# A gated attention layer with routed experts: shared FFN and experts in one program, shared down projection last

## The chip, the core and the metric

One NeuronCore of a Trainium2 chip runs the whole kernel. The metric is device microseconds of one execution. The engines are TensorE (PE in the rows; PEld its weight loads), VectorE (DVE), ScalarE (ACT), GpSimd (POOL) and SyncE (SP, which here only issues DMAs). Each works through its own instruction stream in order and waits on semaphores.

## The reference

```python
x = x + jnp.tanh(g_xattn[0]) * xattn(layernorm(x), ctx_2048, ...)   # 8 x 112 tokens, width 512
x = x + jnp.tanh(g_ffn[0]) * ffn(layernorm(x), ...)

def ffn(x, ...):                                # T = 896 tokens, E = 8 experts, 2 chosen, INTER = 352
    scores = sigmoid(X @ gate_w.T)
    _, idx = top_k(scores + router_bias, 2)
    w = scores at idx, divided by their sum     # gate_full: (T, E)
    y = (silu(X @ W1[e]) * (X @ W3[e])) @ W2[e]
    out = sum over e of y[e] * gate_full[:, e]
    shared = (silu(X @ sw1.T) * (X @ sw3.T)) @ sw2.T      # 704 hidden channels
    return out + shared
```

Everything is float32 in and out.

## The kernel before

The kernel is written without a scheduler: each stage is a Python function that opens a block with one instruction stream per engine, and the order on an engine is the order in the source. At the end of a block all engines meet. The stages are `self_projections`, `attention`, `out_projection`, `shared_pair` and `experts`; the change touches the last three.

Precision comes from splitting each float32 operand in two fp32r tiles, hi (a copy) and lo (the operand minus hi). `mm3` multiplies hi by hi, hi by lo and lo by hi, so each product is three matmuls. Usually ScalarE makes hi and VectorE lo.

`out_projection` (L1041) goes over 7 tiles of 128 tokens: 48 matmuls with the output weights, the residual `x1`, a layernorm whose rows go to DRAM (`x2_rows`), and a turned copy in `x2h`, `x2l` (the transpose, line L1225, waits for VectorE's `x2t_lo` of the tile before).

`shared_pair` (L1248) computes the shared FFN. The hidden channels come in 6 groups j (five of 128, one of 64), the tokens in two halves s of 448; n = 2j + s counts them. For each n TensorE does 24 matmuls (12 in the last group), ScalarE a silu (L1393), VectorE the product (L1505), GpSimd its hi and lo (L1352, L1354). Between these stand the router's steps: logits after group 0, their transpose after group 1, picking and counting (L1536, L1537 on TensorE) after group 2, a chain of small VectorE operations that place pairs and experts after groups 3 and 4. Then GpSimd scatters token and weight of each chosen pair to a slot table in DRAM (14 scatters, L1359), SyncE reads the table back (L1318), VectorE makes the token indices (L1512) and GpSimd gathers the first two tiles of rows (L1026). Meanwhile TensorE does the shared down projection, 7 tiles of 18 matmuls, and VectorE adds each to `x1` (L1508).

`experts` (L1577) walks 21 blocks of up to 128 slots, each block one expert. `block_at` lets even and odd blocks walk two halves of the slot list, so that a block two later often has the same expert; then the gather of its weights loads nothing. Weight buffers, row buffers and PSUM banks alternate by parity. In pass i TensorE does the first half of the up projection of block i, turns block i-1's hidden rows (`u_turn`), does the second half, turns the rows of block i+1 (`x_turn`) and does the down projection of block i-1 (`outputs`). ScalarE and VectorE split weights for the next block; half of the down weights' lo is GpSimd's. At the end, the results of all blocks are in DRAM (`expert_rows`), and for each token tile GpSimd gathers its two rows (`y_back`, L1672), VectorE adds them, scales by the gate, adds `x1`, and SyncE stores.

The few lines that matter for GpSimd's place in the loop:

```python
if i + 2 < NBLK:
    load_up(i + 2)
    pool.wait_ge(xt, i + 1)
    gather_rows(nc, xg[par][:], scratch["x2"], routed, i + 2).then_inc(x_in[par], 16)
pool.wait_ge(down_hi, 2 * i + 2)
cols = down_cols(1)
nc.gpsimd.tensor_tensor(wdl[par][:, cols], raw_down(par)[:, cols], f32(wdh[par][:, cols]), ALU.subtract).then_inc(down_lo2, 1)
if i + 2 < NBLK:
    load_down(i + 2)
```

Filler matmuls (`keep_busy`) stand at the borders of stages, to keep TensorE's clock up.

## Time and profile before

| | us |
|---|---|
| median of 3 runs (965.17 to 968.94) | 965.78 |
| the profiled execution | 969.9 |
| its span, first to last instruction | 968.1 |

| engine | busy, share of the span |
|---|---|
| TensorE | 864.4 us, 89% |
| VectorE | 610.5 us, 63% |
| ScalarE | 466.4 us, 48% |
| GpSimd | 448.2 us, 46% |

The mean granted clock of TensorE is 0.969 of 2.4 GHz. The profile's page gives busy time by engine and by slice, the chain of work that ended last, and the costliest groups of instructions; the trace answers for any stretch, tile or engine with single instructions and with what ended each wait. An average over the span mixes stages that have different limits, so the stretches are to be read one by one.

### The profile page before, as it was taken

The page shows a single profiled execution, that of the slowest core. Times are in us where ns is not written, and L with a number is a line of the kernel's source. Part 1 is how long each engine was busy: PE and PEld are TensorE (multiplying, and loading weights), DVE is VectorE, ACT ScalarE, POOL GpSimd, SP SyncE. Part 2 cuts the span into 40 slices and gives each one's busy share as a digit, 9 for nine tenths or more (in the row PEclk, how much of TensorE's full clock was granted, in tenths as well). Part 3 has the DMA queues.
Part 4 walks back from the last instruction along what each step waited for, and adds up shares of the span by engine and source line. Part 5 has one row for each costly group of instructions (what it writes and reads, how often), then busy time and mean ns, then how long its engine had stood idle before and what let it go on. Part 6 is the DMA issues. An engine that isn't in the chain of part 4 may idle for free. (4 is left out here: it accounts for less than half of the span.)

```text
span 968.1 us, 12983 instructions
## 1 busy us (share of the span) xinstructions
PE 864.4 (89%) x4341; PEld 726.0 (75%) x4341; DVE 610.5 (63%) x1185; ACT 466.4 (48%) x835; POOL 448.2 (46%) x488
## 2 busy tenths in 40 slices
PE   4999997899999999999999878998989798999860
PEld 3778885688888888888888766877977587888740
DVE  5887844576767666777768553442451487988744
ACT  2542242466666666666667542202210376788640
POOL 2657743335353535353523100003646376887825
PEclk9999999999999999999999998999999999999985
DMA  6144456121212121212001375442020414222327
GB/s 252 55 160 146 148 192 149 49 68 51 77 51 77 52 77 52 77 52 77 20 20 29 105 237 142 131 169 73 1 93 1 126 53 149 66 77 77 114 81 225
DMA packets 73410, 93.22 MB, mean 96 GB/s; under 512 B 34256, under 2 KB 49280, under 8 KB 71168
## 3 DMA queue, kind: packets, MB, share of 16 engines
q1 hardware_dynamic: 62912, 72.36, 23.9%
q0 software_dynamic: 9424, 18.18, 6.3%
q10 hardware_dynamic: 1008, 1.84, 0.5%
q8 instruction: 36, 0.59, 0.3%
q14 instruction: 30, 0.25, 0.1%
HBM read 102.61 MB, written 27.62 MB: 135 GB/s over the span
## 5 line engine op out<-in xcount | busy, mean ns | idle before, releaser
L741 POOL TENSOR_SCALAR probs<-probs,row_inv 112x487 f32<-112x487 f32 x128 | 86.7, 690 | 171.9 <-DVE row_inv L871 171.9
L807 ACT ACTIVATE probs<-bank,neg_bias,rq 112x487 f32<-112x487 f32 x128 | 97.1, 759 | 41.7 <-DVE neg_bias L887 39.5
L1738 DVE TENSOR_TENSOR expert_up_lo<-expert_raw,expert_up_hi 128x1408 fp32r<-128x1408 f32 x42 | 82.0, 1955 | 27.7 <-ACT expert_up_hi L1682 27.7
L784 ACT ACTIVATE p_t_hi<-bank 125x448 fp32r<-125x448 f32 x128 | 69.8, 545 | 50.7 <-PE bank L962 50.7
L861 DVE TENSOR_TENSOR p_t_lo<-bank,p_t_hi 125x448 fp32r<-125x448 f32 x128 | 79.4, 621 | 17.7 <-ACT p_t_hi L784 15.1
L878 DVE CUSTOM_DVE_ANT_0 bank<-bank,mask 112x487 f32<-112x487 f32 x128 | 85.0, 664 | 4.3 <-PE bank L184 4.3
L182 PE MATMUL bank<-wctx_hi,ctx_t_hi 128*125 128x512 f32 x192 | 79.6, 415 | 1.0 <-DVE k_tok L829 0.7
L962 PEld LDWEIGHTS bank<-ident,probs 112*125 112x125 f32 x512 | 75.7, 188 | 5.9
L183 PE MATMUL bank<-wctx_lo,ctx_t_hi 128*125 128x512 f32 x192 | 76.3, 397 | 0.0
L184 PE MATMUL bank<-wctx_hi,ctx_t_lo 128*125 128x512 f32 x192 | 76.3, 397 | 0.0
L962 PE MATMUL bank<-ident,probs 112*125 112x112 f32 x512 | 75.2, 269 | 0.0
L182 PE MATMUL bank<-w_hi,xt_hi 128*128 128x512 f32 x168 | 68.5, 408 | 5.9 <-DVE w_lo L426 5.4
L183 PE MATMUL bank<-w_lo,xt_hi 128*128 128x512 f32 x168 | 67.4, 401 | 0.0
L184 PE MATMUL bank<-w_hi,xt_lo 128*128 128x512 f32 x168 | 67.3, 401 | 0.0
L1682 ACT ACTIVATE expert_up_hi<-expert_raw 128x1408 fp32r<-128x1408 f32 x42 | 57.9, 1381 | 16.2 <-DMA expert_raw<-in_wup,weight_index 16.2
L182 PE MATMUL bank<-expert_up_hi,xg_t_hi 128*128 128x352 f32 x168 | 57.9, 345 | 3.7 <-DVE xg_t_lo L1747 2.5
L333 POOL TENSOR_TENSOR q_out<-rope_a,rope_b 128x512 f32<-128x512 f32 x35 | 44.9, 1296 | 33.0 <-DVE rope_b L500 20.5
L182 PE MATMUL bank<-k_t_hi,q_t_hi 128*112 128x488 f32 x128 | 54.4, 425 | 4.4 <-DVE q_t_lo L857 1.9
L182 PE MATMUL bank<-p_t_hi,v_tok_hi 125*128 125x448 f32 x128 | 50.7, 396 | 5.3 <-DVE p_t_lo L861 4.1
L183 PE MATMUL bank<-expert_up_lo,xg_t_hi 128*128 128x352 f32 x168 | 55.0, 327 | 0.0
L184 PE MATMUL bank<-expert_up_hi,xg_t_lo 128*128 128x352 f32 x168 | 54.9, 327 | 0.0
L182 PE MATMUL bank<-wo_hi,o_hi 128*128 128x512 f32 x112 | 46.3, 414 | 8.0 <-DVE o_lo L1176 4.9
(229 smaller groups left out, 2332.0 us busy)
## 6 DMA issues: line engine op xcount, KB each, us to landing
wraw<-in_wqkv SPq DMA_DIRECT2D x8, 1024.0 KB, 5.5
q_roped<-q_out SPq DMA_DIRECT2D x28, 256.0 KB, 2.0
q_tok<-q_roped SPq DMA_DIRECT2D x8, 896.0 KB, 5.7
attn_t<-o_t SPq DMA_DIRECT2D x32, 224.0 KB, 2.4
ctx_raw<-in_ctxt SPq DMA_DIRECT2D x8, 750.0 KB, 4.7
expert_rows<-y_rows SPq DMA_DIRECT2D x21, 256.0 KB, 2.1
expert_raw<-attn_t SPq DMA_DIRECT2D x3, 1024.0 KB, 6.1
up_raw<-in_sw SPq DMA_DIRECT2D x5, 512.0 KB, 7.0
```

Of the source, the lines that this page charges most:

```text
L182: nc.tensor.matmul(out, wh, xh, start=start, stop=False)
L183: nc.tensor.matmul(out, wh, xl, start=False, stop=False)
L184: return nc.tensor.matmul(out, wl, xh, start=False, stop=stop)
L333: nc.gpsimd.tensor_tensor(qo[buf][:], ra[buf][:], rb[buf][:], ALU.add).then_inc(roped, 1)
L741: nc.gpsimd.tensor_scalar(p[:, 0:NKEY], p[:, 0:NKEY], ri[:, col:col + 1], 1.0, ALU.mult, ALU.mult).then_inc(normed, 1)
L784: nc.scalar.activation(pT[g % 2][0][:, :, h * L:(h + 1) * L], pbank[h % 2][0:CR, 0:NKT * L].rearrange("r (t l) -> r t l", t=NKT), ACT.Copy ...
L807: nc.scalar.activation(Pm[(g % 2) * REP + h][:, 0:NKEY], sbank[h % 2][0:L, 0:NKEY], ACT.Exp, bias=nb[:, col:col + 1], scale=c["rq"][:, bas ...
L861: nc.vector.tensor_tensor(pT[g % 2][1][:, :, h * L:(h + 1) * L], pbank[h % 2][0:CR, 0:NKT * L].rearrange("r (t l) -> r t l", t=NKT), f32(p ...
L878: nc.vector.tensor_tensor_reduce(out=scores, in0=scores, in1=mask[:], scale=1.0, scalar=MASKED, op0=ALU.add, op1=ALU.max, accum_out=mx[:, ...
L962: mm = nc.tensor.transpose(pbank[h % 2][0:CR, t * L:(t + 1) * L], p[:, t * CR:(t + 1) * CR], c["ident"][0:L, 0:L])
L1682: nc.scalar.activation(wuh[i % 2][:, up_cols(p)], raw[i % 2][:, up_cols(p)], ACT.Copy).then_inc(up_hi, 1)
L1738: V.tensor_tensor(wul[i % 2][:, cols], raw[i % 2][:, cols], f32(wuh[i % 2][:, cols]), ALU.subtract).then_inc(up_lo, 1)
```

## The change

`shared_pair` and `experts` become one function and one block, `shared_and_experts`. Its parts:

- The logits are made inside `out_projection`, tile by tile one step behind the transpose, as true float32 matmuls with the turned rows as weights and the 8 gate columns as the moving side, into one PSUM bank. The last tile's stand at the head of the new block. The small constants load earlier, from SyncE's queue in `out_projection`. The split of the gate weights, the copy of the logits and their transpose are gone.
- The router's chain stands earlier and in pieces between the halves. The slots of first choices are scattered before those of second choices.
- VectorE writes the shared product to `hidden` (float32, kept); GpSimd no longer splits it. The shared down weights are loaded in the new block, and split by ScalarE and VectorE.
- Expert weights for blocks 0 and 1 are gathered, and block 0's split, within the shared part. Rows have four buffers (`NXG`) and are asked for ahead of the weights. VectorE does both halves of the down weights' lo.
- The shared down projection comes last: tile 0 before the last expert output, tiles 1 to 6 after it, in banks 1 and 3, from splits (`hh`, `hl`) that lie in the experts' up weight buffers. The last sum adds the pair of rows, then the bank, then scales.
- The filler matmuls of the two old stages are gone.

```diff
@@ out_projection, TensorE
                     x2t(n - 2, par)
+                    if n >= 3:
+                        pe.wait_ge(tl, n - 2)
+                        pe.wait_ge(routed["small_in"], SMALL_LOADS * 16)
+                        logits(nc, lbank, x2h, x2l, routed["gate_w"], n - 3)
...
+def logits(nc, bank, x2h, x2l, gate_w, t):
+
+    cols = slice(t * 128, (t + 1) * 128)
+    parts = [(m, kt) for m in (x2h, x2l) for kt in range(KT)]
+    for n, (m, kt) in enumerate(parts):
+        mm = nc.tensor.matmul(bank[:, t * E:(t + 1) * E], f32(m[:, kt, cols]), gate_w[:, kt, :], start=n == 0, stop=n == len(parts) - 1)
+    return mm
@@ GpSimd
+                scatter(0)
+                pool.wait_ge(wset, 1)
+                load_expert_up(0)
+                scatter(1)
+                load_expert_down(0)
+                pool.wait_ge(dlo, 1)
+                load_expert_up(1)
...
+                load_rows(0)
+                load_rows(1)
+                pool.wait_ge(h_done, 2 * NJ)
+                nc.gpsimd.memset(u[:, INTER:], 0.0).then_inc(padded, 1)
+                load_rows(2)
+                load_rows(3)
+                for i in range(2, NBLK):
+                    if i + 2 < NBLK:
+                        load_rows(i + 2)
+                    load_expert_up(i)
+                    load_expert_down(i - 1)
...
-                    pool.wait_ge(down_hi, 2 * i + 2)
-                    cols = down_cols(1)
-                    nc.gpsimd.tensor_tensor(wdl[par][:, cols], raw_down(par)[:, cols], f32(wdh[par][:, cols]), ALU.subtract).then_inc(down_lo2, 1)
@@ ScalarE
+                split(0)
+                split(1)
+                act.wait_ge(lgt, 1)
+                nc.scalar.activation(sc[:], lb[:, 0:NTT * E].rearrange("l (b e) -> l b e", b=NTT), ACT.Sigmoid).then_inc(sigm, 1)
+                act.wait_ge(down_raw_in, 32)
+                nc.scalar.activation(dh[:, 0:NFT, :], draw[:, 0:NFT, :], ACT.Copy).then_inc(dhi, 1)
...
+                shared_hi(0)
                 y_copy(NBLK - 2)
                 u_hi(NBLK - 1)
+                shared_hi(1)
+                shared_hi(2)
                 y_copy(NBLK - 1)
+                for t in range(3, NTT):
+                    shared_hi(t)
@@ VectorE
+                        down_rest(i - 1, 0)
+                        down_rest(i - 1, 1)
...
+                def output(t):
+                    dve.wait_ge(d_done, t + 1)
+                    dve.wait_ge(pair_added, t + 1)
+                    V.tensor_tensor(yg[1][t], db[t % 2][:], yg[0][t], ALU.add).then_inc(summed, 1)
+                    dve.wait_ge(summed, t + 1)
+                    if t >= 2:
+                        dve.wait_ge(oout[t % 2], 16 * (t // 2))
+                    V.scalar_tensor_tensor(out=ob[t % 2], in0=yg[1][t], scalar=c["tanhg"][:, 1:2],
+                                           in1=x1[:, t, :], op0=ALU.mult, op1=ALU.add).then_inc(oset, 1)
...
+                shared_lo(0)
+                u_lo(NBLK - 1)
+                shared_lo(1)
+                shared_lo(2)
+                for t in range(3, NTT):
+                    shared_lo(t)
+                for t in range(NTT):
+                    add_pairs(t)
+                    output(t)
@@ TensorE
+                def shared_down(t):
+                    if t >= 2:
+                        pe.wait_ge(summed, t - 1)
+                    pe.wait_ge(slo, t + 1)
...
                 u_turn(NBLK - 1)
+                pe.wait_ge(dlo, 1)
+                shared_down(0)
                 outputs(NBLK - 1)
+                for t in range(1, NTT):
+                    shared_down(t)
```

GpSimd in the expert loop, one pass before. A semaphore is shown by the name of the first one that had its number, so `tanh_s` here is the turned rows' `xt`.

```order
L1019 DMA expert_raw<-in_wdown,weight_index 128x1536 [waits expert_down_los2,expert_down_los]
L1019 DMA expert_raw<-in_wup,weight_index 128x2816 [waits expert_up_los]
L1026 DMA x_rows<-x_rows,token_index 128x512 [waits tanh_s]
L1663 TENSOR_TENSOR expert_down_lo<-expert_raw,expert_down_hi 128x768 [waits expert_down_his]
L1019 DMA expert_raw<-in_wdown,weight_index 128x1536 [waits expert_down_los2,expert_down_los]
```

The same engine and place now:

```order
L1038 DMA x_rows<-x_rows,token_index 128x512 [waits x_turned]
L1031 DMA expert_raw<-in_wup,weight_index 128x2816 [waits expert_up_los]
L1031 DMA expert_raw<-in_wdown,weight_index 128x1536 [waits expert_down_los]
L1038 DMA x_rows<-x_rows,token_index 128x512 [waits x_turned]
L1031 DMA expert_raw<-in_wup,weight_index 128x2816 [waits expert_up_los]
```

The subtraction has left GpSimd, and the gather of rows stands ahead of both gathers of weights.

VectorE in the same loop before, one pass (`k_ss` and `k_r` are semaphores of the turned hidden rows, `rows_stored0`, `rows_stored1` those of the silu and of the up matmuls, `q_r` that of the rows' hi):

```order
L1743 TENSOR_TENSOR expert_down_lo<-expert_raw,expert_down_hi 128x768 [waits expert_down_his]
L1738 TENSOR_TENSOR expert_up_lo<-expert_raw,expert_up_hi 128x1408 [waits expert_up_his]
L1751 TENSOR_TENSOR hidden_t_lo<-bank,hidden_t_hi 128x384 [waits k_ss]
L1767 SCALAR_TENSOR_TENSOR hidden<-bank,slots,silu 128x352 [waits k_r,rows_stored1,rows_stored0]
L1747 TENSOR_TENSOR xg_t_lo<-bank,xg_t_hi 128x512 [waits q_r]
```

And now:

```order
L1650 TENSOR_TENSOR expert_down_lo<-expert_raw,expert_down_hi 128x768 [waits expert_down_his] x2
L1645 TENSOR_TENSOR expert_up_lo<-expert_raw,expert_up_hi 128x1408 [waits expert_up_his]
L1658 TENSOR_TENSOR hidden_t_lo<-bank,hidden_t_hi 128x384 [waits q_r]
L1724 SCALAR_TENSOR_TENSOR expert_hidden<-bank,slots,expert_silu 128x352 [waits tanh_s,h3_done,gate_silued]
L1654 TENSOR_TENSOR xg_t_lo<-bank,xg_t_hi 128x512 [waits xg_his]
```

The first row now stands for two operations of that size where it was one; the rest of the order is as it was.

TensorE at the end of the program before: the last turn and the last expert output.

```order
L1812 MATMUL bank<-ident,hidden 128x128 [waits roped,k_fin]
L1812 MATMUL bank<-ident,hidden 128x128 x2
L182 MATMUL bank<-expert_down_hi,hidden_t_hi 128x512 [waits expert_down_los2,mul_a,expert_down_los,roped]
L183 MATMUL bank<-expert_down_lo,hidden_t_hi 128x512
L184 MATMUL bank<-expert_down_hi,hidden_t_lo 128x512
...
L1627 UNCONDITIONAL_BRANCH
```

And now; `xt_los` is the semaphore of the shared splits (`slo`), `xt_psum` that of the sums (`summed`):

```order
L1776 MATMUL bank<-ident,expert_hidden 128x128 x2
L181 MATMUL bank<-down_hi,expert_up_hi 128x512 [waits xt_los,down_los]
...
L181 MATMUL bank<-expert_down_hi,hidden_t_hi 128x512 [waits rows_stored1,expert_down_los,q_ss]
...
L181 MATMUL bank<-down_hi,expert_up_hi 128x512 [waits xt_los]
...
L181 MATMUL bank<-down_hi,expert_up_hi 128x512 [waits xt_los,xt_psum]
...
L1369 UNCONDITIONAL_BRANCH
```

One tile of shared down matmuls stands between turn and output, and six behind the output; from the third tile on each waits for the sum of the tile two before it.

## Rows read from the trace of the kernel before

**Rows 1.** Stretches: start:end, us, then busy (x) of PE, PEld, DVE, ACT, POOL, clock, DMA.
```profile
656.45:764.86 108.41, 98.47 (x446) 82.12 (x447) 38.27 (x95) 20.05 (x27) 55.05 (x56) 0.98 0.16 46
764.86:930.49 165.63, 146.13 (x802) 129.70 (x803) 132.59 (x120) 119.64 (x158) 118.55 (x77) 0.96 0.31 98
930.49:938.80 8.31, 6.98 (x36) 5.55 (x34) 3.88 (x4) 3.30 (x6) 1.84 (x1) 1.00 0.09 34
938.80:968.10 29.30, 0.00 (x1) 0.00 (x0) 10.11 (x14) 0.60 (x1) 14.50 (x14) 0.57 0.62 197
```

**Rows 2.** Chain of waits, one pass of the loop and the end: start, us, what.
```profile
850.19 1.51 POOL expert_raw L1019
...
852.01 0.99 POOL expert_raw L1019
...
853.30 2.15 POOL x_rows L1026
...
855.48 1.87 POOL expert_down_lo L1663
...
959.93 4.27 DMA y_back<-expert_rows,slot_of
```

**Rows 3.** Waits: who for whom, us in total, times, longest.
```profile
ACT expert_up_hi L1682 <- DMA expert_raw<-in_wup,weight_index: 16.2, 7, 4.9
```

**Rows 4.** Weight subtractions: ns min/median/max; then two instructions that overlap: start, us.
```profile
L1738 DVE TENSOR_TENSOR expert_up_lo<-expert_raw,expert_up_hi x42: 1609/1618/3070, 763.1 to 924.6; 128x1408 fp32r<-128x1408 f32 x42
...
L1743 DVE TENSOR_TENSOR expert_down_lo<-expert_raw,expert_down_hi x21: 946/953/2595, 773.7 to 933.3; 128x768 fp32r<-128x768 f32 x21
...
818.55 1.63 DVE L1738 TENSOR_TENSOR expert_up_lo<-expert_raw,expert_up_hi 128x1408 fp32r<-128x1408 f32 x1 [0.71 <-ACT expert_up_hi L1682]
...
818.64 2.42 POOL L1019 DMA_INDIRECT expert_raw<-in_wdown,weight_index  x1 [1.61 <-DVE expert_down_lo L1743]
```

**Rows 5.** Timeline of ScalarE, two neighbouring silus of the loop.
```profile
818.64 0.47 ACT L1720 ACTIVATE silu<-bank 128x352 f32<-128x352 f32 x1
...
825.49 0.47 ACT L1720 ACTIVATE silu<-bank 128x352 f32<-128x352 f32 x1 [0.20 <-PE bank L184]
```

**Rows 6.** Timeline of ScalarE in the shared FFN, silu 1, idle before it.
```profile
669.05 0.54 ACT L1393 ACTIVATE wo_raw<-bank 128x448 f32<-128x448 f32 x1 [4.41 <-PE bank L184]
```

**Rows 7.** Timeline of weight loads: the two fp32 matmuls that count pairs.
```profile
695.84 0.39 PEld L1536 LDWEIGHTS bank<-chosen,before 128*128 128x128 f32 x2
696.15 0.30 PEld L1537 LDWEIGHTS bank<-chosen,ones 128*128 128x128 f32 x2
```

**Rows 8.** Output projection: a copy after its turn; all turns, busy, mean ns, idle.
```profile
648.68 0.60 ACT L1157 ACTIVATE x2t_hi<-bank 128x512 fp32r<-128x512 f32 x1 [10.78 <-PE bank L1225]
...
L1225 PE MATMUL bank<-ident,xn 128*128 128x128 f32 x28 | 4.3, 274 | 2.6 <-DVE x2t_lo L1204 2.6
```

**Rows 9.** Timeline of VectorE, one of seven additions of a shared down tile.
```profile
739.25 0.75 DVE L1508 SCALAR_TENSOR_TENSOR x<-bank,tanhg,x 128x512 f32<-128x512 f32 x1 [3.76 <-PE bank L184]
```

**Rows 10.** Scatters (busy, mean ns, idle); DMA issues and median us from issue to landing.
```profile
L1359 POOL DMA_INDIRECT slot_table<-payload,slot_of x14 | 13.7, 980 | 4.1 <-issue 4.1
...
slot_table<-payload,slot_of POOLq DMA_INDIRECT x14, 3.2
...
expert_raw<-in_wup,weight_index POOLq DMA_INDIRECT x2, 7.0
...
x_rows<-x_rows,token_index POOLq DMA_INDIRECT x2, 3.5
...
slots<-slot_table SPq DMA_DIRECT2D x1, 21.0 KB, 3.7
```

**Rows 11.** Timeline of TensorE after the gap at 921 us.
```profile
924.19 0.63 PE L183 MATMUL bank<-expert_down_lo,hidden_t_hi 128*128 128x512 f32 x1
924.62 0.63 PE L184 MATMUL bank<-expert_down_hi,hidden_t_lo 128*128 128x512 f32 x1
```

**Rows 12.** Timeline of VectorE, its first addition of two gathered rows.
```profile
946.56 0.69 DVE L1778 TENSOR_TENSOR y_sum<-y_back 128x512 f32<-128x512 f32 x1 [10.18 <-DMA y_back<-expert_rows,slot_of]
```

More of the change, by code:

```diff
@@ new lines, in _, with scatter @@
+                nc.gpsimd.memset(ones[:], 1.0).then_inc(cleared, 1)
+                pool.wait_ge(cleared, 3)
+                nc.gpsimd.memset(hidden[TAIL:, NFT, :], 0.0).then_inc(cleared, 1)
+                def scatter(i):
+                    pool.wait_ge(placed, i + 1)
+                    for t in range(NTT):
+                        nc.gpsimd.indirect_dma_start(scratch["slots"], bass.IndirectOffsetOnAxis(ap=slot[:, i, t:t + 1], axis=0),
+                                                     pay[:, i, t, :], None).then_inc(scattered[i], 16)
@@ L1506, in _ @@
[L1506 to L1512 removed]
+                        then(V.tensor_copy(pay[:, i, :, 0], routed["token"][:]))
@@ new lines, in place_pairs, with place_experts @@
+                        then(V.tensor_copy(slot[:, i, :], pos[:, i, :]))
+                        dve.sem_inc(placed, 1)
+                def place_experts():
+                    blk = routed["blk"]
+                    then(V.tensor_scalar(ex[:], blk[:], ends[:, 0:1], None, ALU.is_ge))
+                    for e in range(1, E - 1):
+                        then(V.scalar_tensor_tensor(out=ex[:], in0=blk[:], scalar=ends[:, e:e + 1], in1=ex[:], op0=ALU.is_ge, op1=ALU.add))
+                    then(V.tensor_scalar(wrow[:], ex[:], 128.0, routed["row"][:, 0:1], ALU.mult, ALU.add))
+                    then(V.tensor_tensor(held[:], ex[:, 2:], ex[:, :NBLK - 2], ALU.is_equal))
+                    then(V.scalar_tensor_tensor(out=wrow[:, 2:], in0=held[:], scalar=NO_LOAD, in1=wrow[:, 2:], op0=ALU.mult, op1=ALU.add))
+                    V.tensor_copy(widx[:], wrow[:]).then_inc(wset, 1)
```

744 lines of the change are left out of this document (326 added, 418 removed).

## The prediction

> **What bounds the kernel now.** I read the stretches first, then the chain of waits, then each stage's engines. The profiled execution spans 968.1 us and took 969.9 us. Up to 656.45 us (projections, attention, output projection) the change adds only the logits. The rest falls into four stretches [rows 1]: 108.4 us from the entry of the shared FFN to the first expert matmul, 165.6 us of expert blocks up to the last block's silu, 8.3 us to the last expert output, and 29.3 us in which TensorE does nothing. A TensorE of 89% over the span hides these: its last 29.3 us are idle, and in the expert stretch it is busy 146 of 165.6 us, partly at the lower clock.
>
> In the expert stretch the chain of waits runs through GpSimd alone: gather of down weights, gather of up weights, gather of token rows, half a subtraction, then again [rows 2]. From 850.19 to the subtraction at 855.48 with its 1.87, and 0.85 more to the next gather, one pass takes 8.0 us; its neighbours take 7.3. So GpSimd paces the loop, and weights arrive late as well: ScalarE waited 16.2 us in 7 waits for them [rows 3]. Where GpSimd had caught up, two silus stand 6.85 us apart [rows 5]; 21 blocks at the mean of this stretch take about 8.06 each.
>
> **The change part by part.** T is the entry of the shared FFN.
>
> Logits in the output projection. Steady, ScalarE's copy of a turned tile comes every 10.78 + 0.60 = 11.38 us, and TensorE's 48 matmuls and 4 turns fill all of it; its only waits at the turns are 2.6 us on the last two tiles [rows 8]. So what is put in its queue costs its full time. Each tile gets 8 fp32 matmuls with 8 moving columns. The nearest rows are the pair-counting matmuls: two loads per fp32 matmul, and the loads of the second matmul start 0.31 us after those of the first, with 0.30 us for its two [rows 7]; loads are spaced about 0.11 us. I take 0.21 us per matmul, 1.7 us per tile; at 0.16 it would be 1.3, and at twice the loads 3.4. Six tiles lie before T: three are fully exposed (5.1), the fourth fills 1.5 of those 2.6 us, the fifth costs 0.4 (its 1.7 displace the other 1.1 and some), the sixth 1.7. Sum **+7.2** (5 to 15). The seventh lies after T beside the 2.4 us in which the first weight split is made, so it costs nothing; were that cover gone, 1.7.
> The Trainium skill (FP8 and Floating Point Precision, TensorE Precision Notes) gives true fp32 as four passes. This trace shows two load-and-multiply pairs for each such matmul [rows 7]; by four separate loads the term would be some 15 us, an estimate from the page's count and this trace's spacing.
>
> Shared FFN, T to the first expert matmul. TensorE starts at T+2.4 as before. Two neighbouring silus are 4.41 + 0.54 = 4.95 us apart [rows 6], the pace of 24 matmuls; 10 such halves and two of 2.47 give 54.5, then 0.4 for counting pairs and 0.4 for turning the first rows: T+57.7. Gone are the seven down tiles (3.76 + 0.75 = 4.51 us from one addition to the next [rows 9], 31.6 in all), TensorE's wait while VectorE runs the router in one piece, the 5.0 us of logits between the halves, the program border (about 3) and the fill of the experts (from 760.3 to 764.86). Against this: ScalarE now copies the down weights before its first silu. The 1.4 MB should land near T+8, the copy of 2560 and 512 columns takes 2.9 us by the copy rate of 1408 columns in 1.38 us, so silu 0 ends near T+12.8 instead of T+8 and the third half waits 0.7 us. Router steps take 0.25 us each and sit between halves; each half's product is made 1 to 2 us before it is needed.
> The tight spot is the slot table. First half of the slots placed at T+24.2; GpSimd issues seven scatters at a pitch of 1.27 [rows 10], one weight gather, seven more: 20 us, plus what VectorE's subtractions hold up. A gather that starts inside a VectorE subtraction ends about 0.85 us after it: the subtraction from 818.55 ends at 820.18, the gather begun at 818.64 ends at 821.06, 2.42 us long instead of 1.0 [rows 4]. Five such subtractions (up to 2.9 us) cost about 4 us. Last scatter T+47.1, landed after 3.2, table after 3.7, row gather 3.5 [rows 10]: first rows at T+57.3, wanted at T+55.7. TensorE waits 1.6 us, and the chain behind (split, subtraction, last half) ends at **T+60.2** (57.7 to 68). In that range the top is one more lock per scatter. Before it was 108.4: **-48.2**.
>
> Expert loop. GpSimd loses its subtraction (1.86) and the 0.85 behind it; only three gathers remain, 1.0 to 2.4 us each, below 6 us in most passes. Rows are asked for 4 blocks ahead. VectorE gains a half subtraction of 0.95 us, but its 1408-column ones fall back from up to 3.07 to 1.61 us because no GpSimd arithmetic holds them [rows 4]; its sum is two at 1.53, two at 0.87, and 0.47, 0.49, 0.60: 6.4 us. ScalarE's sum stays 5.9. TensorE's own work is 6.75 us: 24 matmuls at 0.16, 9 at 0.232, seven turns. So TensorE becomes the bound, as in the block of 6.85 [rows 5]. I take 6.9 per block. Up weights are issued when their buffer is free instead of when GpSimd comes round: for the load at 802.16 that is some 6 us earlier, with 7.0 us to landing [rows 10] and about 6.9 us before ScalarE wants it; 2 us of the 16.2 remain. 2.2 for the first silu, 6.6 for the first block, 19 times 6.9, and 2: **141.9**, against 165.6: **-23.7** (-27 to -8).
>
> Last block. After its turn TensorE gets one shared down tile, 4.5 us, in place of a 1.3 us wait for `hidden_t_lo`: 8.3 becomes 11.3, **+3.0** (the split of that tile, a copy of 0.8 and a subtraction of 0.95, lies beside the outputs of block 19).
>
> End. E is the last expert output (938.80 before). Six down tiles follow it. Tile 1 runs at once. Tile 2 needs the bank of tile 0, and that is read only when the first pair of rows is back: before, VectorE's first addition stood at E+7.8 [rows 12]. The pair sum and the bank's addition add 1.45, two late gathers behind the shared splits 0.8: TensorE starts tile 2 at E+10.2, after 5.7 us of idling. Behind it gathers come every 2.54 us (two of 1.27), faster than tiles of 4.51, so nothing else waits: 5 tiles are 22.6. After the idle gap TensorE runs at the lower of its two levels, 1.2 GHz: the 512-column matmuls then stand 0.43 us apart instead of 0.23 [rows 11], for 9 to 15 matmuls after the gap near 921 us: +2.4 (0 to 4). The last addition, scaling and store take 3.9 as before, 0.2 the wake-up. **39.3** against 29.3: **+10.0** (7 to 14). The gathers that set the end before [rows 2], 14 of them and their landing, are now covered by matmuls.
>
> Sum: 968.1 + 7.2 - 48.2 - 23.7 + 3.0 + 10.0 = 916.4 us of span; with the 1.8 outside the span, 918.2. The median of the runs is 4.1 below the profiled execution's 969.9, so I forecast **914 us**.
>
> **Rivals.**
> *VectorE's subtractions lock GpSimd's gathers.* VectorE now runs four of them per block instead of three. If each of the three gathers is caught (2.4 us, the longest seen) with 0.3 between, a pass is 8.1 us and GpSimd stays the bound: 20 blocks at 8.0 instead of 6.9, +22, 936 us. For it: held gathers of 2.15 and 2.42 us [rows 2, 4]. Against: a pass with three of them has no subtraction left, and rows and weights have slack of blocks.
> [...]
> *Nothing waits.* The table is in time, the loop runs at 6.75, the logits cost 1.3 a tile: 2.5, 5 and 2 us less, and 2 less in the tail: 903 us. Against: TensorE's 6.75 leaves no room for any turn-around.
> *TensorE drops to 1.2 GHz in the loop.* Now it has no filler matmuls and small waits at each block. A block would take 24 x 0.293 + 9 x 0.43 + 1.2 = 12.1 instead of 6.9 us, +5.2; from the tenth such block the gain of 52 us is gone. All 20 give 1018 us. Against: the clock is 0.96 in this stretch [rows 1] with larger waits.
> *The change doesn't do what it says* (prefetching rows four ahead is undone because GpSimd's queue is in order): a late weight gather delays rows behind it. The price is that of late weights, at most the old 14 us: 928.
>
> **How the numbers follow.** Forecast 914 with its own range 906 to 926: 0.64. Nothing waits, 903: 0.10. GpSimd locked, 936: 0.13. In-order queue, 928: 0.09. Low clock over half of the loop, 970 and more: 0.02; the last 0.02 is spread between. The range 902 to 937 reaches into the second, third and fourth and leaves out some 0.1 to 0.2. A measurement of this kernel can tell about 0.5%, 5 us, from no change: faster 0.97, same 0.01, slower 0.02.
>
> **What would show it.** The output projection's tile pitch near 13.1; first expert matmul 60 us after T; silus 6.9 us apart and no GpSimd on the chain; one TensorE gap of 5 to 6 us after the second down tile, then 0.43 us spacing for a few us; matmuls to about 4 us before the end. A loop pace above 7.5, a gap of over 5 us before block 0, or a lower clock inside the loop would make it wrong.

## The result, and the profile after

| | before | after |
|---|---|---|
| median, us | 966.94 | 923.61 |
| range, runs | 965.17 to 968.94, 4 | 921.66 to 925.65, 4 |
| profiled execution, us | 969.9 | 925.2 |
| its span, us | 968.1 | 923.4 |

The ratio is 0.9546, with a 95% interval of 0.9518 to 0.9573: 43 us less, 9.6 us above the forecast of 914 and inside its own range of 906 to 926.

The page of the changed kernel, its busy times and the head of its chain of waits:

```profile
PE 860.7 (93%) x4405; PEld 729.0 (79%) x4405; DVE 613.5 (66%) x1216; ACT 472.5 (51%) x841; POOL 370.8 (40%) x436
...
PE 18%; DMA 4%; DVE 2%; POOL 2%; issue 1%; ACT 1%; POOLq 0%; DVEq 0%; SPq 0%
```

The last row gives shares of the span. In the kernel before GpSimd headed that chain with 11%, and TensorE had 1%.

The stretches of the changed kernel, with the columns of [rows 1]: from the first turned tile of the output projection to T, T to the first expert matmul, first to last silu of the experts, last silu to the last expert output, and the end:

```profile
599.10:661.30 62.20, 61.91 (x327) 52.67 (x326) 22.19 (x31) 9.69 (x11) 3.75 (x11) 0.97 0.32 102
661.30:730.40 69.10, 59.56 (x288) 54.80 (x289) 33.24 (x90) 20.11 (x25) 25.19 (x23) 0.93 0.35 102
732.60:871.70 139.10, 135.21 (x790) 123.14 (x789) 129.72 (x139) 118.72 (x157) 70.66 (x57) 1.00 0.34 110
871.70:884.20 12.50, 11.50 (x55) 9.06 (x54) 6.18 (x9) 5.50 (x9) 0.00 (x0) 1.00 0.07 28
884.20:923.40 39.20, 29.83 (x109) 21.01 (x107) 18.15 (x25) 3.53 (x5) 15.01 (x14) 0.91 0.47 148
```

In the loop TensorE is now busy 135.21 of 139.10 us, and GpSimd 70.66, where it had been busy 118.55 of 165.63 [rows 1]. Two stretches are still not TensorE's: 9.5 us of the second and 9.4 of the last. In the second, TensorE waits for its first token rows. The waits of the first expert rows' turn, and then parts of GpSimd's timeline ahead of it (start, us, instruction, idle before it and who ended that); the first row is the scatter that was held longest:

```profile
PE bank L1757 <- DMA x_rows<-x_rows,token_index: 9.1, 1, 9.1
```

```profile
697.87 3.67 POOL L1401 DMA_INDIRECT slot_table<-payload,slot_of  x1 [0.30 <-issue]
...
708.17 1.54 POOL L1401 DMA_INDIRECT slot_table<-payload,slot_of  x1 [0.30 <-issue]
710.02 1.04 POOL L1031 DMA_INDIRECT expert_raw<-in_wdown,weight_index  x1 [0.30 <-issue]
711.37 1.01 POOL L1031 DMA_INDIRECT expert_raw<-in_wup,weight_index  x1 [0.31 <-issue]
721.63 2.11 POOL L1038 DMA_INDIRECT x_rows<-x_rows,token_index  x1 [9.26 <-DVE token_index L1704]
```

The last scatter ends at 709.71, and the table is asked for at 711.28, amid two gathers of expert weights. The chain of waits of the same stretch gives the price of that load, and the issues between 705 and 725 us show what lay beside it (KB where known, median us to landing):

```profile
708.17 3.04 DMA slot_table<-payload,slot_of
...
711.28 9.35 DMA slots<-slot_table
...
721.63 4.44 DMA x_rows<-x_rows,token_index
```

```profile
slots<-slot_table SPq DMA_DIRECT2D x1, 21.0 KB, 9.4
expert_raw<-in_wdown,weight_index POOLq DMA_INDIRECT x1, 5.9
expert_raw<-in_wup,weight_index POOLq DMA_INDIRECT x1, 9.0
```

21 KB take 9.4 us, about as long as the larger gather beside them (9.0). The prediction had this load at 3.7. In the last stretch there is the gap that it did foresee, 5.4 us ahead of tile 2, with the lower clock behind it (0.43 us from matmul to matmul, as in [rows 11]):

```profile
894.06 0.79 PE L181 MATMUL bank<-down_hi,expert_up_hi 128*128 128x512 f32 x1 [5.40 <-DVE expert_raw L1671]
894.65 0.63 PE L182 MATMUL bank<-down_lo,expert_up_hi 128*128 128x512 f32 x1
895.08 0.63 PE L183 MATMUL bank<-down_hi,expert_up_lo 128*128 128x512 f32 x1
```

### The profile page after: what moved, and what is told of

Its sections match the earlier page's. It is cut to its first block and busy times, and to the rows that moved or that the text cites. A ratio compares the mean times of both kernels' runs of the same rounds, so it can differ in the third digit from the quotient of the medians.

```text
span 923.4 us, 13047 instructions
## 1 busy us (share of the span) xinstructions
PE 860.7 (93%) x4405; PEld 729.0 (79%) x4405; DVE 613.5 (66%) x1216; ACT 472.5 (51%) x841; POOL 370.8 (40%) x436
## 5 line engine op out<-in xcount | busy, mean ns | idle before, releaser
L783 ACT ACTIVATE p_t_hi<-bank 125x448 fp32r<-125x448 f32 x128 | 69.7, 545 | 50.7 <-PE bank L961 50.7
L1645 DVE TENSOR_TENSOR expert_up_lo<-expert_raw,expert_up_hi 128x1408 fp32r<-128x1408 f32 x42 | 67.9, 1616 | 3.6 <-ACT expert_up_hi L1465 3.6
L182 PE MATMUL bank<-w_lo,xt_hi 128*128 128x512 f32 x168 | 67.4, 401 | 0.0
L181 PE MATMUL bank<-p_t_hi,v_tok_hi 125*128 125x448 f32 x128 | 50.7, 396 | 5.4 <-DVE p_t_lo L860 4.1
L407 ACT ACTIVATE sq<-bank 128x512 f32<-128x512 f32 x35 | 20.8, 598 | 63.8 <-PE bank L183 45.6
```

The lines of the kernel that those rows point to most:

```text
L181: nc.tensor.matmul(out, wh, xh, start=start, stop=False)
L182: nc.tensor.matmul(out, wh, xl, start=False, stop=False)
L783: nc.scalar.activation(pT[g % 2][0][:, :, h * L:(h + 1) * L], pbank[h % 2][0:CR, 0:NKT * L].rearrange("r (t l) -> r t l", t=NKT), ACT.Copy ...
L1645: V.tensor_tensor(wul[i % 2][:, cols], raw[i % 2][:, cols], f32(wuh[i % 2][:, cols]), ALU.subtract).then_inc(eup_lo, 1)
```

## The experiments

Theory A: the slot table's load is slow because it shares the DMA engines with 2.2 MB of expert weights, asked for within 1.3 us of it. B: the loop got faster because GpSimd lost its half subtraction. C: the gap in the end is the PSUM bank of tile 0, which waits for the first gathered rows. D: the logits cost 1.8 us a tile, mostly exposed. All kernels start from the changed one, and an edit stands against it. This table is read from their profiled executions: the five stretches as above, but the second up to the first silu (71.3 us in the changed kernel) and the last two together.

| run | median (range), us | first turn to T | T to silu 0 | silu 0 to 20 | to the end |
|---|---|---|---|---|---|
| changed kernel | 923.61 (921.66 to 925.65) | 62.2 | 71.3 | 139.1 | 51.7 |
| e1_rows_first | 922.36 (921.05 to 924.58) | 60.7 | 67.4 | 139.1 | 51.8 |
| e8_weights_early | 923.35 (921.21 to 925.58) | 60.6 | 70.2 | 138.9 | 50.5 |
| e10_up_between_rows | 917.57 (913.99 to 919.78) | 60.7 | 61.9 | 136.5 | 50.8 |
| e4_seven_banks | 917.51 (916.72 to 920.28) | 60.6 | 70.2 | 138.3 | 43.7 |
| e12_both | 909.18 (906.48 to 911.46) | 62.2 | 62.3 | 136.6 | 43.7 |
| e3_rows_two_ahead | 924.53 (921.46 to 926.23) | 60.7 | 70.1 | 138.6 | 50.8 |
| e2_pool_sub | 949.21 (948.82 to 949.81) | 60.6 | 69.8 | 164.8 | 51.5 |
| e11_pool_memset | 934.16 (932.68 to 937.47) | 62.3 | 70.0 | 148.8 | 50.9 |
| e5_logits_head | 934.91 (932.38 to 937.97) | 53.2 | 89.9 | 138.6 | 50.7 |
| e14_fewer_fillers | 908.11 (905.67 to 913.53) | 60.8 | 64.0 | 137.2 | 43.7 |
| e15_logits_split | 909.26 (908.78 to 912.70) | 59.9 | 65.0 | 137.4 | 43.7 |
| e13_both_pool | 911.36 (910.17 to 913.28) | 60.7 | 64.8 | 138.7 | 43.6 |

### The slot table: three places for the weight gathers

e1_rows_first:

```diff
                 scatter(1)
-                load_expert_down(0)
-                pool.wait_ge(dlo, 1)
-                load_expert_up(1)
...
                 load_rows(0)
                 load_rows(1)
+                load_expert_down(0)
+                pool.wait_ge(dlo, 1)
+                load_expert_up(1)
```

> Edit: GpSimd asks for the weights of down 0 and up 1 only after the first two row gathers, so nothing large is in the DMA queues while SyncE reads the slot table. Theory A (the table's load shares the DMA engines with the 2.2 MB of the two weight gathers): the load takes 3.7 to 4.5 us again instead of 9.35, the first x_turn's wait falls from 9.1 to 3 to 4 us; the weights of block 1 now land late, at about 728 us, and take 1 to 2 us of it back at block 1. Sum: 3 to 6 us less than the changed kernel, 918 to 921 us. Rival (the load is slow by itself: 2688 packets of 8 bytes, behind 14 scatters whose landing overlaps it): still 9 us or more, same wait, and the time 0 to 2 us longer for the late weights.

e8_weights_early:

```diff
                 load_expert_up(0)
-                scatter(1)
                 load_expert_down(0)
+                scatter(1, 0, 4)
                 pool.wait_ge(dlo, 1)
                 load_expert_up(1)
+                scatter(1, 4, NTT)
```

> Edit: the gathers of down 0 and up 1 stand ahead of the last scatters (down 0 before the second group, up 1 after its fourth scatter) instead of after them. Theory A: the last scatter comes 2.2 us later, but the weights have mostly landed when the table is read, so that load takes about 4 us instead of 9.35; first rows 3 to 4 us earlier, no late weights: 3 to 4 us less than the changed kernel, 919 to 921. Rival (the load is slow by itself): load still 9 us, first rows 2.2 us later, 2 us more than the changed kernel.

In both the load of the table falls to a third. Its issue and its landing in e1_rows_first:

```profile
L1380 SPq DMA_DIRECT2D slots<-slot_table x1: 377/377/377, 709.7 to 709.7; - x1
...
DMA to landing us min/median/max: 3.4/3.4/3.4
```

and in e8_weights_early:

```profile
L1380 SPq DMA_DIRECT2D slots<-slot_table x1: 377/377/377, 716.5 to 716.5; - x1
...
DMA to landing us min/median/max: 3.3/3.3/3.3
```

In e1_rows_first the scatters stand as before and the load has the same packets; only its neighbours are gone. So theory A holds for the load, and "slow by itself" falls. The Trainium skill (DMA: Bandwidth & Descriptors, "Queues, rings and completion order") says that each DMA engine takes turns between the queues that have work for it, a packet at a time; the trace agrees with that in direction, 9.4 against 3.4 us.

The time hardly moved, though: 1.3 and 0.3 us, inside the ranges, where 3 to 6 and 3 to 4 were expected. In e1_rows_first the rows' turn waits only 0.2 us, but TensorE waits again one block on:

```profile
PE bank L181 <- DVE xg_t_lo L1654: 7.0, 1, 7.0
PE bank L1757 <- DMA x_rows<-x_rows,token_index: 0.2, 1, 0.2
```

In front of `xg_t_lo` of block 1 ScalarE has the split of the weights of up 1, for which it waited 6.4 us. I had put 1 to 2 us on that. In e8_weights_early the table could be asked for only at 716.5, 4.8 us after the last scatter had ended (711.74) instead of 1.6: now the scatters' landing was late. Up 1 had been issued at 706.48, so the weights lay beside the last scatters; that they delayed these is my reading, and no run isolates it.

e10_up_between_rows has the large and urgent gather directly behind the first rows, and the other last:

```diff
                 load_rows(0)
+                pool.wait_ge(dlo, 1)
+                load_expert_up(1)
                 load_rows(1)
+                load_expert_down(0)
```

> Edit: GpSimd's order behind the scatters is rows 0, up 1, rows 1, down 0 (the run with both weight gathers behind both rows lost 7.0 us at block 1 to the weights of up 1, which landed behind those of down 0). Theory A says: table in 3.4 us, no wait of over 0.5 us at the first x_turn, and up 1, now first of the two and 1 us earlier, lands some 3 us earlier, about when ScalarE wants it. All 9 us of the wait are won: silu 0 of the experts at 724 to 726 instead of 732.6, the time 7 to 9 us under the changed kernel, 915 to 917. Rival (weights landing behind rows are late whatever their order, since 2.2 MB need about 6 us and ScalarE wants up 1 before its first silu): PE waits 3 to 5 us at block 1, and the gain is 3 to 5 us.

Silu 0 stands at T+61.9 instead of 71.3, and the median is 6.0 us lower, less than the 7 to 9 expected. TensorE's waits there are down to 1.8 us for `xg_t_lo`, so theory A holds. The profiled execution (913.99 us) is the fastest of its six, so its stretches show more gain than the median. The loop is 2.6 us shorter too, which I had not expected. Most of it is one interval, from silu 4 to silu 5: 7.2 us instead of 9.3. The up weights asked for 0.5 us ahead of silu 4 landed after 6.4 us instead of 8.5. Why they landed sooner stays open.

### The end: seven banks

```diff
-        db = (banks[1], banks[3])
+        db = [banks[i] for i in (1, 3, 0, 2, 6, 7, 5)]
...
                 def shared_down(t):
-                    if t >= 2:
-                        pe.wait_ge(summed, t - 1)
+                    if t == NTT - 1:
+                        pe.wait_ge(y_read, NBLK - 1)
```

> Edit: the seven tiles of the shared down projection get seven PSUM banks (1, 3, 0, 2, 6, 7, 5, all free by then) instead of two, and the wait for VectorE's sum of the tile two before is gone. Theory C (the 5.4 us stall of TensorE after the second tile is only the wait for tile 0's bank, which waits for the first gathered pair): the stall and the low clock behind it (some 15 matmuls at 0.43 instead of 0.23 us) go, the tail from the last expert output to the end falls from 39.2 to 31 to 32 us: 7 to 8 us less than the changed kernel, 916 us. Rival (the splits of hidden on ScalarE and VectorE, or the gathers of rows, are next behind the bank): a wait of 2 to 5 us stays at tiles 2 to 4 or VectorE falls behind, and the gain is 0 to 4 us.

The end from the last expert output is 31.0 us instead of 39.2, and its clock 0.99 instead of 0.91:

```profile
884.60:915.60 31.00, 27.02 (x108) 18.98 (x106) 18.43 (x25) 3.47 (x5) 14.43 (x14) 0.99 0.58 187
```

TensorE has no wait left in it. Behind the first tile VectorE waits for gathered rows 0.4 to 0.8 us at five tiles, and 1.11 us for TensorE at the last, so both are almost balanced. The stretch falls by 8.2 us, as expected, the median by 6.1, a little less than the 7 to 8 expected. Theory C holds, and no other wait of TensorE took the bank's place.

e12_both has both edits, that of e10_up_between_rows and that of e4_seven_banks.

> Edit: the order of gathers rows 0, up 1, rows 1, down 0 together with the seven PSUM banks for the shared down projection. The two causes lie in different stretches and should add: 6 us (measured for the banks) and 7 to 9 us, so 908 to 911 us, faster than both kernels. Rival (a gain at the start of the experts is given back later, as a loop that starts earlier meets its weights later): 914 to 916.

Both together: 909.18 us, 14.4 under the changed kernel; against the kernel before 0.941 (0.9383 to 0.9438). The two add (6.0 and 6.1 alone): T to silu 0 is 9.0 us shorter, the end 8.0, the loop 2.5. This is faster than both kernels, and "given back later" falls.

### The loop: who paid for the subtraction

> Edit: rows are asked for two blocks ahead instead of four (the four buffers stay), so each row gather waits for the turn of the block two before, as in the kernel before the change. Theory B (what the loop gained came from the subtraction taken off GpSimd, not from the rows' lead): silus stay 6.95 us apart, the time changes by less than 2 us. Rival (the lead of four blocks carries part of the gain): TensorE waits for rows 0.5 to 2 us in most blocks, pace 7.3 or more, and 8 to 40 us more.

```diff
-                    if i >= NXG:
-                        pool.wait_ge(xt, i - NXG + 1)
+                    if i >= 2:
+                        pool.wait_ge(xt, i - 1)
...
-                load_rows(2)
-                load_rows(3)
                 for i in range(2, NBLK):
-                    if i + 2 < NBLK:
-                        load_rows(i + 2)
+                    load_rows(i)
```

The loop takes 138.6 us against 139.1, and the median moves by 0.9: the rows' lead of four blocks is worth nothing measurable here.

> Edit: the second half of the lo part of each expert's down weights goes back to GpSimd in the expert loop (20 of the 21 blocks and the last), all else as in the changed kernel, rows still asked for four blocks ahead. Theory B (the loop's gain came from taking this subtraction off GpSimd, which paced the loop): silus 7.4 to 7.7 us apart instead of 6.85, GpSimd back on the chain of waits, loop 150 to 156 us instead of 139.1, time up by 11 to 17 us, 935 to 941. Rival (the gain came from asking for rows and weights earlier, since GpSimd no longer waits for a turn between them): pace stays 6.9 to 7.0 and the time rises by 0 to 3 us.

```diff
+                def down_rest(i):
+                    pool.wait_ge(edown_hi, 2 * i + 2)
+                    cols = down_cols(1)
+                    nc.gpsimd.tensor_tensor(wdl[i % 2][:, cols], raw_down(i % 2)[:, cols], f32(wdh[i % 2][:, cols]), ALU.subtract).then_inc(edown_lo2, 1)
...
+                    if i >= 3:
+                        down_rest(i - 3)
                     load_expert_down(i - 1)
```

The loop takes 164.8 us, 8.24 per block, 25.7 more, and the median rises by 25.6. That is more than I expected, and more than the loop had gained: before the change its silus spanned 161.1 us (769.37 to 930.49), 22.0 more than after. From silu 2 on GpSimd is not on the chain of waits. VectorE is. So theory B, as written, falls, and its rival too. The timeline of VectorE, then of GpSimd, one pass:

```profile
788.75 3.44 DVE L1657 TENSOR_TENSOR expert_up_lo<-expert_raw,expert_up_hi 128x1408 fp32r<-128x1408 f32 x1 [0.86 <-ACT expert_up_hi L1477]
792.11 0.55 DVE L1670 TENSOR_TENSOR hidden_t_lo<-bank,hidden_t_hi 128x384 fp32r<-128x384 f32 x1
...
793.66 1.61 DVE L1657 TENSOR_TENSOR expert_up_lo<-expert_raw,expert_up_hi 128x1408 fp32r<-128x1408 f32 x1
```

```profile
787.81 0.99 POOL L1031 DMA_INDIRECT expert_raw<-in_wup,weight_index  x1 [1.73 <-DVE expert_up_lo L1657]
788.83 1.86 POOL L1418 TENSOR_TENSOR expert_down_lo<-expert_raw,expert_down_hi 128x768 fp32r<-128x768 f32 x1
791.54 1.53 POOL L1031 DMA_INDIRECT expert_raw<-in_wdown,weight_index  x1 [0.85 <-POOL expert_down_lo L1418]
```

The same subtraction takes 3.44 us where GpSimd's lies beside it, and 1.61 where nothing does. 1.86 + 1.61 = 3.47: the two run one after the other, not side by side. TensorE waits for what stands behind that subtraction, and ScalarE hardly waits for weights:

```profile
PE bank L181 <- DVE hidden_t_lo L1670: 21.6, 16, 1.8
...
ACT expert_up_hi L1477 <- DMA expert_raw<-in_wup,weight_index: 0.7, 1, 0.7
```

A fill of the same length, which reads nothing, tells this from GpSimd's mere busy time:

```diff
+                def idle_work(i):
+                    pool.wait_ge(edown_hi, 2 * i + 2)
+                    if i:
+                        pool.wait_ge(idled, i)
+                    nc.gpsimd.memset(idle[:], 1.0).then_inc(idled, 1)
```

> Edit to the changed kernel: in the place of the expert loop where the run with the half subtraction on GpSimd had that subtraction (18 of the 21 blocks), GpSimd now fills an unused tile of 2200 columns, about 1.9 us, with the same wait ahead of it and a wait for its end behind it; the subtraction stays on VectorE. That run had 8.24 us per block, its VectorE subtraction of 1408 columns took 3.44 instead of 1.61 us beside GpSimd's, and no GpSimd instruction was on its chain. Theory B2 (the subtraction costs the loop time because it holds VectorE's own, which stands on the chain; GpSimd's busy time is not the price): a fill that reads nothing holds nothing, pace 6.85 to 7.1, 0 to 4 us more than the changed kernel. Theory B (GpSimd's own time paces the loop): 8.2 us per block again and about 25 us more. Rival (any GpSimd write of that length holds VectorE): VectorE's 1408-column subtraction takes 3.4 us here too, pace near 8.2.

VectorE's subtractions and GpSimd's fill in that run (ns min/median/max):

```profile
L1655 DVE TENSOR_TENSOR expert_up_lo<-expert_raw,expert_up_hi x42: 1611/1616/1626, 708.6 to 875.3; 128x1408 fp32r<-128x1408 f32 x42
```

```profile
L1419 POOL MEMSET idle_tile<- x18: 1949/1958/1965, 742.0 to 864.7; 128x2200 f32 x18
```

No subtraction of the 42 is held, and most blocks run at 6.85 us. But the loop is 148.8 us, 9.7 more than in the changed kernel and more than the 0 to 4 expected, since weights come late again:

```profile
ACT expert_up_hi L1475 <- DMA expert_raw<-in_wup,weight_index: 9.3, 5, 4.7
```

The loss isn't spread over the passes: two intervals between silus near the start (11.5 and 8.1 us) and the last two (10.2 and 9.4) hold it, and the other sixteen are at 7.2 or below. So GpSimd's time (1.96 us and 0.79 up to the next gather) can cost something by itself, by late weights. It isn't a part of the 25.7, though: with the subtraction on GpSimd weights were late once, by 0.7 us, and each of its steady passes carries the hold. There the hold accounts for the loss. In the kernel before the change it was otherwise. Its chain ran through GpSimd's own queue [rows 2], with VectorE's two weight subtractions on 5.8% of the stretch, and only 14 of the 42 wide ones were held, by 14 us in all. Putting the subtraction back behind the gather of up weights does not bring that queue back, so no run divides the loop's gain of 22.0 us between GpSimd's shorter queue and the hold; only the lead of the rows is excluded.

The Trainium skill (SBUF — State Buffer, "SBUF: two separate sides") says that whichever of a VectorE operation with two inputs in SBUF and a GpSimd operation that reads SBUF starts first has the port pair that the two share for the whole instruction. The trace agrees that one waits for the whole of the other, 3.44 us beside a subtraction and 1.62 beside a fill. On who goes first it does not: VectorE's was recorded as starting 0.08 us ahead of GpSimd's, and it is the one that waited.

e13_both_pool turns this round on top of both repairs: the shared down weights' lo part goes to GpSimd, ahead of the scatters.

```diff
+                pool.wait_ge(dhi, 2)
+                nc.gpsimd.tensor_tensor(dl[:, 0:NFT, :], draw[:, 0:NFT, :], f32(dh[:, 0:NFT, :]), ALU.subtract).then_inc(dlo, 1)
...
-                down_rest_shared()
```

> Edit: the version with both repairs, and the lo part of the shared down weights (2560 and 512 columns) made by GpSimd in its 24 us wait ahead of the scatters instead of by VectorE beside them. By the measured 1.87 us for 768 columns GpSimd takes 7.5 us, from T+9.5 to T+17, while VectorE runs the router's chain. For it: VectorE loses 3.5 us of work and no scatter is held by its 2.9 us subtraction, so the table is read 2.4 us earlier; but the first turn waits only 0.3 us in this version. Theory (GpSimd's two-input arithmetic holds VectorE, as in the expert loop, where 1.61 us became 3.44): the router's operations, two of them with inputs in SBUF each 0.25 us, are held for up to 7 us, first scatter at T+28 to T+32 instead of T+25.2, experts 2 to 5 us later, 911 to 914. Rival (small operations slip between): first scatter at T+25 to 26, time 908 to 909.

The first scatter starts at T+27.1 instead of T+25.3, and the median is 911.36 us. Of the router's operations two were held, each to the end of a GpSimd subtraction; the first, on 56 columns, took 3.52 us instead of 0.22. GpSimd:

```profile
672.14 5.72 POOL L1421 TENSOR_TENSOR down_lo<-expert_raw,down_hi 128x2560 fp32r<-128x2560 f32 x1 [8.55 <-ACT down_hi L1508]
677.94 1.28 POOL L1423 TENSOR_TENSOR down_lo<-expert_raw,down_hi 64x512 fp32r<-64x512 f32 x1
```

VectorE beside it:

```profile
673.88 0.62 DVE L1571 TENSOR_TENSOR shared_hidden<-bank,wo_raw 128x448 f32<-128x448 f32 x1 [4.71 <-ACT wo_raw L1518]
674.42 3.52 DVE L1597 TENSOR_TENSOR gates_f<-chosen,scores 128x56 f32<-128x56 f32 x1
...
678.22 1.04 DVE L1599 TENSOR_SCALAR weight_sum<-weight_sum 128x7 f32<-128x7 f32 x1
```

The product that reads a PSUM bank (0.62 us) was not held, nor was a reduction with one input that started at 677.97, between the two held ones. So the hold is as the expectation had it, but of 1.8 us at the first scatter instead of 3 to 7, since only two operations were held. Its price is less sure: the medians differ by 2.2 us, and the ranges overlap.

### The logits and the fillers

e5_logits_head leaves the logits out of the output projection and makes all seven at the head of the block:

```diff
-                    if n >= 3:
-                        pe.wait_ge(tl, n - 2)
-                        pe.wait_ge(routed["small_in"], SMALL_LOADS * 16)
-                        logits(nc, lbank, x2h, x2l, routed["gate_w"], n - 3)
...
+                for t in range(NTT):
+                    mm = logits(nc, lb, x2h, x2l, routed["gate_w"], t)
+                mm.then_inc(lgt, 1)
```

> Edit: the logits of all seven tiles stand at the head of the new block, none inside the output projection. Theory D (six tiles at 1.8 us, of which some 3.5 us filled waits and 7.2 were exposed): T comes 7 us earlier, the first shared matmul stands at T+12.6 instead of T+2.4, and the router, on whose chain the first rows hang, is 10.8 us later against T. Net 3 to 4 us more than the changed kernel, 926 to 928. Rival (inside the output projection the logits cost about 4 us or less and the rest of that stretch's growth is something else): T only 4 us earlier and 6 to 7 us more, 930.

From the first turned tile to T it takes 53.2 us, 7.4 less than the 60.6 of most runs with the logits inside: theory D's price is right. Its other half is not: 11.3 us more, where 3 to 4 were expected. The seven tiles did not take 12.6 us but 23, at a granted clock of 0.54, though TensorE was busy throughout:

```profile
655.00:678.00 23.00, 23.00 (x114) 22.96 (x115) 2.73 (x4) 3.82 (x5) 1.02 (x3) 0.54 0.35 110
```

e14_fewer_fillers, on top of both repairs:

```diff
                     if not has(n, 1):
-                        keep_busy(nc, c, banks[7], 10)
+                        keep_busy(nc, c, banks[7], 2)
...
                 over_steps(pe, step)
-                keep_busy(nc, c, banks[7], 5)
```

> Edit: the version with both repairs (gathers in the order rows 0, up 1, rows 1, down 0; seven banks), and in the output projection the 10 filler matmuls ahead of the last turn cut to 2, the 5 behind the last logits left out. Theory: the logits now fill the waits for which the fillers stood. In the changed kernel the 10 fillers took 4.12 us at the lower clock from 653.5 on, while the row that the turn waits for was ready at 654.6: 3.0 us lost; the 5 at the end 1.4. So the shared part begins 4 to 4.5 us earlier and the time falls to 904 to 906 us. Rival (the fillers still hold the clock up): the logits and the first shared matmuls run at the lower clock for longer, and the 4 us are given back: 908 to 911.

908.11 us, not to be told from 909.18. The clock answers it, before and behind T. First e12_both, then e14_fewer_fillers:

```profile
650.00:662.00 12.00, 12.00 (x77) 10.68 (x75) 4.14 (x8) 1.79 (x3) 0.74 (x2) 0.86 0.13 48
662.00:675.00 13.00, 12.28 (x62) 10.92 (x62) 5.54 (x16) 7.75 (x8) 1.16 (x4) 0.87 0.60 210
```

```profile
650.00:662.00 12.00, 10.63 (x70) 10.04 (x68) 4.57 (x9) 2.93 (x5) 1.84 (x6) 0.71 0.21 72
662.00:675.00 13.00, 13.00 (x54) 11.95 (x54) 6.65 (x21) 7.05 (x7) 0.06 (x1) 0.74 0.52 189
```

The silu of the second half stands at T+15.6 instead of T+14.0. In e12_both the ten fillers had themselves run at the lower clock. Against e10_up_between_rows, where they ran at the full one, T comes no earlier (60.8 against 60.7 us) and silu 0 2.1 us later. The rival was right: leaving 13 of the 15 fillers out gains nothing that can be measured.

e15_logits_split, also on top of both repairs, makes the logits from split parts, 12 pairs instead of 16:

```diff
+    for kt in range(KT):
+        mm = mm3(nc, bank[:, t * E:(t + 1) * E], x2h[:, kt, cols], x2l[:, kt, cols], routed["gate_h"][:, kt, :], routed["gate_l"][:, kt, :], kt == 0, kt == KT - 1)
```

> Edit: the version with both repairs, and the logits as split products (x2t_hi and x2t_lo with the hi and lo part of the gate columns, 12 load and multiply pairs per tile) instead of true float32 matmuls with their 16 pairs; ScalarE and VectorE split the 32 gate columns once in the output projection. The logits' price is that of the loads, 0.11 us apart. Theory D2 (a pair costs 0.11 us in either form): a tile costs 1.3 instead of 1.75 us, the stretch from the first turned tile to the start of the shared part shrinks by 2 to 3 us, time 906 to 907 us. Rival (a pair in the split form costs half as much): a tile costs 0.7 us, 5 to 7 us less, 902 to 904. Other rival (they only lengthen the fillers' idle stretch at a lower clock): no change, 909.

Loads stand 0.11 us apart in this form too, so a tile costs 1.3 us, as D2 had it. The median did not move: 909.26. The stretch to T is 59.9 us, 0.7 under the 60.6 of most runs, where D2 had 2 to 3. T to silu 0 is 2.7 longer than in e12_both: the last scatter ended at 708.03, but the table was asked for only at 712.1, 4.1 us later instead of 1.6. Why the scatters' landing varies so (2.2 to 7.0 us over all runs) stays open, and 1 us of gain cannot be seen beside it.

## Why the prediction was right or wrong

- **The span** was forecast at 916.4 and is 923.4. The 7.0 us are: T 2.4 earlier, the shared part 8.9 longer, first expert matmul to last silu 0.6 shorter, the last block 1.2 longer, the end 0.1 shorter. That the median lies inside the range is in part luck: nothing in the prediction foresaw the early T, and 2.4 us more would have put it at 926, the range's edge.
- **The failed step** is in the shared part: "Last scatter T+47.1, landed after 3.2, table after 3.7, row gather 3.5". The last scatter started at T+46.9 and had landed at T+49.9, which is near. The table took 9.35, because GpSimd had asked for 2.2 MB of weights around it. The 3.7 came from [rows 10], where no such load is beside it. Between its landing and the gather of rows lay 1.0 us for the indices and the issue, which the sum did not have, and the rows took 4.4. I had counted the weight gather between the scatters as GpSimd's time, and put the two behind them at nothing: I did not ask what they do to the DMA engines. So TensorE waited 9.1 us instead of 1.6, and what followed began at the lower clock (448-column matmuls 0.37 us apart, then 0.21). The stretch of 69.1 us lies above the range given for it (57.7 to 68), and a gap of over 5 us before block 0 was named as a sign of being wrong. With the order mended (e10_up_between_rows) silu 0 stands at T+61.9; the forecast was T+60.2 for the matmul and 2.2 more, T+62.4.
- **Held scatters.** The prediction gave about 4 us to subtractions that hold a scatter. The largest was one of 3.67 us beside VectorE's subtraction of the shared down weights (2.82 us from 697.83), about 2.7 more than its 0.96; with the three others it makes 4.4. Right in kind and in size.
- **The logits** were forecast at +7.2. A tile's pitch is 13.13 us (13.1 forecast), and e5_logits_head gives 7.4. In the profiled execution of the changed kernel they cost 9.0 (62.2 against 53.25 before), since there the ten fillers ran at the lower clock, 4.12 us instead of 2.54. T came early all the same, because the first turned tile stood at 599.1 instead of 603.2; the other runs have it anywhere from 600.0 to 602.8.
- **The loop.** "GpSimd loses its subtraction": the forecast of 6.9 us per block and 139.7 us from silu to silu met 139.1. Most intervals are 6.85, and late weights cost 3.7 us in 3 waits, where 2 were left for them. The bound is TensorE, as predicted, VectorE's wide subtractions are all back at 1.61, and e3_rows_two_ahead shows that the lead of the rows has no part in it. I took GpSimd's queue as the pacer, by [rows 2], and the held subtractions of VectorE, up to 3.07 us [rows 4], as an aside. The chain of the kernel before bears that out, but no run isolates it: e2_pool_sub loses 25.7 us by the hold on VectorE, with GpSimd off the chain, and e11_pool_memset 9.7 by late weights. How much of the 22.0 us is the queue's and how much the hold's stays open.
- **GpSimd locked by VectorE**, the rival of 936 us, did not come: GpSimd waits 38.7 us in 16 times for VectorE in the loop of the changed kernel, with 70.7 of 139.1 us busy.
- **The last block**: 12.5 instead of 11.3. By its own terms (8.3, less 1.3, plus 4.5) it should have read 11.5. The other 1.0: the split of the shared tile was said to lie beside the outputs of block 19, but TensorE waited 1.0 us for its lo part at 877.33.
- **The end**: 39.2 instead of 39.3, the gap 5.4 instead of 5.7, and its cause is shown by e4_seven_banks.
- **In-order queue and low clock in the loop**: neither; the clock there is 1.00.
- **Sums in the working** that do not come out: T+24.2, 20 and 4 make T+48.2 and not T+47.1; that, 3.2, 3.7 and 3.5 make T+57.5 and not T+57.3; E+7.8, 1.45 and 0.8 make E+10.05 and not E+10.2; 20 blocks at 6.75 instead of 6.9 are 3 us, not 5; and 8.06 us is the mean of the 20 intervals between silus, not the stretch over 21 blocks (7.9). None changes the forecast by more than about 1 us.

## What to carry to other kernels

Before a small load on a critical chain, look at which transfers are issued shortly before it, on any queue: put the large ones behind what hangs on the small one, and the urgent one of them first. Before a subtraction with two SBUF inputs goes to GpSimd, look at which of VectorE's will stand beside it: here one of them went from 1.61 to 3.44 us, and the loop lost 25.7 us while GpSimd was off its chain. Where a stage's results wait in PSUM for late data, count the banks that are free by then before keeping to two.

## What was not expected of the hardware

- A load of 21 KB took 3.2 to 3.7 us alone (eight kernels) and 9.2 to 9.8 beside weight gathers (six kernels).
- A GpSimd subtraction held VectorE's operations with two SBUF inputs to its end (one of 5.72 us held one of 56 columns), and one with a single input of 7 columns (1.04 us), but not a reduction with one input. A GpSimd fill of 1.96 us and the gathers beside it held none of 42. The other way round VectorE's subtractions did hold gathers and scatters, up to 3.67 us instead of 0.96.
- TensorE's clock was 0.54 over 23 us of logits in which it was busy without a gap. Before that (599 to 656 us) it had run at 1.00. And the same ten fillers, in the same code, took 4.1 us at the lower clock in the profiled executions of the changed kernel, e11_pool_memset and e12_both, and 2.54 at the full one in those of e10_up_between_rows, e4_seven_banks and five others.
